# Dealing out the row-maximum work of a causal attention by unit instead of evenly by step

**Trace summary.** The page is one execution under the profiler, slowest core; times in us unless marked ns, Lnnn a source line. Parts: engine busy times, 40 slices in busy tenths (PEclk is TensorE's granted clock), DMA queues, the critical chain, the costliest instruction groups (busy, mean ns, idle before and its releaser), DMA issues.

```text
span 3953.6 us, 56617 instructions
## 1 busy us (share of the span) xinstructions
PE 3576.0 (90%) x21016; PEld 1456.4 (37%) x21016; DVE 2735.0 (69%) x4469; ACT 2141.6 (54%) x2536; POOL 2383.8 (60%) x1270
## 2 busy tenths in 40 slices
PE   4867888888888899879999999999999999999999
PEld 1331222222222244434444444444444444444443
DVE  5748888888888635766666766666666666676742
ACT  3647888888888843654444444444444444444422
POOL 4214565656565402117788888888888788889800
PEclk7967999999999989969999999999999999999999
DMA  2022002001000100600100110001011010012100
GB/s 77 25 82 45 1 1 34 1 10 25 1 1 1 50 5 20 254 13 24 29 27 28 29 30 28 27 27 28 28 29 29 28 29 27 27 53 70 30 0 5
DMA packets 74012, 126.31 MB, mean 32 GB/s; under 512 B 9861, under 2 KB 26319, under 8 KB 73071
## 3 DMA queue, kind: packets, MB, share of 16 engines
q1 hardware_dynamic: 73744, 122.70, 11.0%
HBM read 88.03 MB, written 34.64 MB: 31 GB/s over the span
## 4 chain that ended last, share of the span: by engine, by line
PE 51%; DVE 4%; ACT 2%; issue 1%; DMA 0%; SPq 0%; DVEq 0%; ACTq 0%
PE PS L2167 19%; PE PS L2141 11%; PE PS L2096 6%; PE PS L2154 5%; PE PS L2114 3%; DVE att_top_piece L2345 2%; DVE att_k_lo L2359 2%; ACT att_k_hi L2259 1%; PE PS L328 1%; PE PS L336 1%; PE PS L329 1%; PE PS L2125 0%; PE PS L2107 0%; PE PS L314 0%; PE PS L2119 0%
## 5 line engine op out<-in xcount | busy, mean ns | idle before, releaser
L2005 POOL TENSOR_TENSOR att_total<-att_total,att_prob 128x1024 f32<-128x1024 f32 x597 | 1544.5, 2587 | 353.3 <-ACT att_prob L2279 305.1
L2279 ACT ACTIVATE att_prob<-PS 128x1024 f32<-128x1024 f32 x816 | 791.1, 1022 | 1006.5 <-PE PS L2154 1006.5
L2345 DVE TENSOR_REDUCE att_top_piece<-PS 128x1 f32<-128x512 f32 (+1 forms) x1586 | 988.0, 665 | 348.7 <-PE PS L2096 338.9
L1659 DVE TENSOR_REDUCE att_top_piece<-PS 128x1 f32<-128x512 f32 (+1 forms) x1485 | 926.6, 664 | 145.3 <-PE PS L1422 131.2
L1580 ACT ACTIVATE att_prob<-PS 128x1024 f32<-128x1024 f32 (+2 forms) x912 | 865.2, 1004 | 170.4 <-PE PS L1454 169.7
L2167 PE MATMUL PS<-att_prob,att_vals 128*64 128x512 f32 x3264 | 792.8, 606 | 3.7 <-issue 2.5
L1422 PE MATMUL PS<-cross_Kstack,cross_Qmax 49*128 49x512 bf16 (+1 forms) x1664 | 324.9, 391 | 185.0 <-DVE att_top_piece L1659 169.4
L1476 PE MATMUL PS<-att_prob,cross_Vst 128*32 128x512 f32 x3264 | 446.5, 609 | 0.4
L1342 POOL TENSOR_TENSOR att_stage<-att_stage,att_run 128x512 f32<-128x512 f32 x150 | 191.5, 1277 | 418.2 <-ACT att_stage L1559 418.2
L2096 PE MATMUL PS<-att_k_hi,att_q_hi 64*128 64x512 f32 (+1 forms) x1664 | 385.6, 461 | 61.8 <-DVE att_top_piece L2345 61.2
L1422 PEld LDWEIGHTS PS<-cross_Kstack,cross_Qmax 49*128 49x128 bf16 x1664 | 93.5, 94 | 686.1 <-DVE att_top_piece L1659 508.8
(11 more groups left out here) (293 smaller groups left out, 3302.1 us busy)
## 6 DMA issues: line engine op xcount, KB each, us to landing
att_vals<-values SPq DMA_DIRECT2D x192, 256.0 KB, 2.6
values<-att_prob SPq DMA_DIRECT2D x14, 1024.0 KB, 4.1
values<-cross_Vall SPq DMA_DIRECT2D x10, 1024.0 KB, 4.2
cross_Kstack<-kparts SPq DMA_DIRECT2D x36, 204.0 KB
f_w<-in_f_w SPq DMA_DIRECT2D x24, 256.0 KB, 3.5
kparts<-att_prob SPq DMA_DIRECT2D x42, 128.0 KB, 1.9
att_vals<-values SPq DMA_DIRECT2D x16, 192.0 KB, 2.3
k_ctxT<-in_ctxT SPq DMA_DIRECT2D x1, 2448.0 KB
```

Source lines behind the costliest of these rows:

```text
L1659: dve.tensor_reduce(top_piece[:, n % 2, s * QT + qt, c:c + 1], PS[:, banks[item][s], 0:w], AX, ALU.max).then_inc(dve_freed, 1)
L2005: pool.tensor_tensor(so_far, so_far, prob[0:rows, j % RING, :, :], ALU.add).then_inc(summed, 1)
L2279: act.activation(prob[:, j % RING, :, :].rearrange("p a b -> p (a b)"), PSf[:, b:b + 2 * HALF], ACT.Exp, scale=scale).then_inc(exped, 1)
L2345: dve.tensor_reduce(top_piece[:, n % 2, s * QT + qt, c:c + 1], PS[:, bank_of(item, s), 0:w], AX, ALU.max).then_inc(dve_freed, 1)
```

**Timings so far.**

| | before |
|---|---|
| median of three runs | 3953.86 us |
| profiled execution, its own time | 3955.31 us |
| span of the profile | 3953.6 us |
| TensorE matmul busy | 3576.0 us (90%) |
| VectorE busy | 2735.0 us (69%) |
| ScalarE busy | 2141.6 us (54%) |
| GpSimd busy | 2383.8 us (60%) |

**Reference program.**

```python
def _L0_attn_ref(x, w_q, w_k, w_v, w_o):
    q = _split_heads(jnp.einsum('bsd,ed->bse', x, w_q))
    k = _split_heads(jnp.einsum('bsd,ed->bse', x, w_k))
    v = _split_heads(jnp.einsum('bsd,ed->bse', x, w_v))
    scores = jnp.einsum('bhqd,bhkd->bhqk', q, k) / jnp.sqrt(jnp.asarray(HEAD_DIM, dtype=x.dtype))
    causal = jnp.tril(jnp.ones((s, s), dtype=bool))
    scores = jnp.where(causal[None, None], scores, -jnp.inf)
    probs = jax.nn.softmax(scores, axis=-1)
    out = jnp.einsum('bhqk,bhkd->bhqd', probs, v)
    ...
x = x + _L0_attn_ref(_layernorm(x, axis=-1), ...)
x = x + _L0_xattn_ref(...)
x = x + _L0_ffn_ref(...)
x = x + _L1_attn_ref(...)
x = x + _L1_xattn_ref(...)
x = x + _L1_ffn_ref(...)
```

**Modification.** The causal attention no longer has a pacing of its own. Before, its goal after step j (the number of m items taken) was the smaller of 8 + 3 (j + 1) and 16 + 2 (j + 1). Now the formula of the other attention holds for both: at the end of unit n all items of unit n + 1 and a lead have been taken, and the steps of the unit share what that asks for evenly. The lead of the causal case is now 4, 8 and then 12 items, instead of a constant 4 that was not used for the steps. For `att1` nothing changes.

```diff
     def lead(n):
-        return 4 if causal else (6 if n >= 1 else 0)
+        return min(12, 4 + 4 * n) if causal else (6 if n >= 1 else 0)
...
     ends = [len([i for i in maxima if i[1] <= n]) for n in range(UNITS)]
     taken = ends[0] + lead(0)
     first = maxima[:ends[0]] + [("t", 0)] + maxima[ends[0]:taken]
-
-    per_step, LEAD = len(maxima) // STEPS, 16
     plan, turned = [], 1
     for j in range(STEPS):
         n, i = steps[j][0], j - base[steps[j][0]]
         count = base[n + 1] - base[n]
         before = ends[n] + lead(n)
         goal = ends[n + 1] + lead(n + 1) if n + 1 < UNITS else len(maxima)
-        goal = before + -(-(goal - before) * (i + 1) // count)
-        if causal:
-            goal = min(len(first) - 1 + (per_step + 1) * (j + 1), LEAD + per_step * (j + 1))
-        goal = max(taken, min(len(maxima), goal))
+        goal = max(taken, min(len(maxima), before + -(-(goal - before) * (i + 1) // count)))
         items = []
         while taken < goal:
             items.append(maxima[taken])
```

**Predicted.** Neither VectorE nor TensorE alone was the limit; the balance inside a pair of units counted. Even 10.9 us plus odd 9.4 us made 20.3 us, 3 us more; five and a half pairs gave 16.5 us, so 3970 us, range 3958 to 3983.

**After the run.** Run time went up by 0.85%.

The change made the kernel slower: 3985.13 us (median of four runs, 3981.13 to 3987.61) against 3951.4 us (the three runs of before and a fourth, of 3943.63 us), a ratio of 1.0085 with a 95% interval from 1.0069 to 1.0100. That is 33.7 us more, twice the 16.5 us forecast, and 2 us above the top of the range.

A forecast was written before the change was run, and what follows sets the result against it.

The forecast's parts named there:

- its sum for one pair, 20.3 us: One even and one odd unit in the causal attention: 10.9 us plus about 9.4 us, 3 us more than before.
- the even stretch at 10.9 us: Two steps of an even unit, 7.27 us before: VectorE's 9.6 us of work plus about 1.3 us lost at the ring.
- That nothing but the order counts: Causal attention, about 170 us of the span: nothing is added or removed, 96 maximum items are only dealt out otherwise.
- the tail (units 14 and 15): End of the causal stage: no maxima left there before or after, and its chain unchanged.
- VectorE's work in the even stretch, put at 9.6 us: Eight items there: 5.1 us for 512-wide reductions, 3.9 us for the diagonal ones, 0.6 us of small work.
- 1.3 us lost at the ring of three banks: Even stretch: about 1.3 us of waiting on top of VectorE's work, estimated from the waits before.
- The odd stretch at 9.4 us: Four steps of an odd unit, 10.11 us before: sheds TensorE's share of four items, 0.7 to 1 us.
- Five and a half pairs at the full price: Units 2 to 13, the first pair hardly shifted: 3 us more a pair, 16.5 us in all.
- The way to the other side: Causal attention: TensorE sets the pace, twelve items of lead let engines slide past each other, 3950 us; same given 0.15.

**Why the prediction had the direction and half the size.**

The main cause of the measured 33.7 us: the loop works through pairs of units, an even one of two steps and an odd one of four. A pair has twelve maximum items (TensorE computes a block of scores, VectorE takes the row maxima out of PSUM), and eight of the twelve were put into the two steps of the even unit. That makes VectorE's queue the limit there (busy 10.99 of 14.21 us), while it idles in the four odd steps (busy 3.23 of 10.16 us), and the waits that this gives TensorE bring its clock from 2.4 down to 1.2 GHz for about 13.5 us of a pair of 24.4 us. The pair grew from 17.38 us to 24.37 us. With TensorE's waits filled by repeated score matmuls, which kept the clock up, the same dealing took 21.74 us a pair: of the 7.0 us, up to 4.4 us are the dealing and at least 2.6 us the clock. (The repeats cost something themselves: with six in place of four the pair took 22.20 us, 0.46 us more. If the first four cost in proportion, 0.9 us, the split is some 3.5 us each, an estimate.) The whole kernel with four repeats took 3966.8 us, 18.3 us less than without them; that is about half of the loss, given back by work that computes nothing.

The step of the prediction that failed is its sum for one pair, 20.3 us. It left TensorE's clock out, a term put at nothing, which was worth 2.6 us or more, and it sized the even stretch at 10.9 us where it took 12.16 us with the clock held.

Lengths of the pairs of units in us, from the first exp of one even unit to that of the next:

| units | before | after | after, with six repeated matmuls ahead of an item |
|---|---|---|---|
| 2, 3 | 21.9 | 25.6 | 22.1 |
| 4, 5 | 17.3 | 24.7 | 22.2 |
| 6, 7 | 17.4 | 24.4 | 22.2 |
| 8, 9 | 17.4 | 25.8 | 22.2 |
| 10, 11 | 17.4 | 24.8 | 22.2 |
| 12, 13 | 19.4 | 28.7 | 23.6 |
| sum | 110.7 | 154.0 | 134.4 |

Point by point:

- That nothing but the order counts, and that the loss lies in the causal attention: right. The stage ended 40.5 us later: 43.3 us from the six pairs, 3.3 us gained in the two units ahead of them (unit 2 began at 83.87 us instead of 87.17 us), and 0.5 us in the tail. The 6.8 us between this and the measured 33.7 us were given back by the unchanged rest of the program. In the two profiles, whose spans differ by 32.4 us, that is 8.1 us, and 5.8 us of them lie before the end of the second attention, where the kernel before had more of the slow clock (its last 36.2 us at a mean of 0.86, the same matmuls after in 32.0 us at 1.00). The change was not shown to cause this. Without this and the 3.3 us the miss would have been larger: the six pairs alone grew by 43.3 us against the 16.5 us forecast. The prediction that the tail (units 14 and 15) would not change was right.
- VectorE's work in the even stretch, put at 9.6 us: too small. It was busy 10.99 us there, 10.37 us in the run with the clock held. The sum left out that the last and widest diagonal item taken in the odd unit is still being reduced when the even unit begins (in the trace after, unit 4 begins with its first exp at 109.50 us, and VectorE works at that item until 110.8 us).
- 1.3 us lost at the ring of three banks: too small. It was 3.2 us after (10.99 of 14.21 us busy) and still 1.8 us at full clock (10.37 of 12.16 us). The likely reason is that with two items a step TensorE's value and score matmuls stand between the items, and with four there is less other work to put between them. So the even stretch, forecast at 10.9 us, took 12.16 us at full clock (with the repeats in it) and 14.21 us as it was.
- The odd stretch at 9.4 us: right at full clock (9.58 us), wrong in the kernel after (10.16 us), since it starts at 1.2 GHz.
- TensorE's clock: missing from the sum altogether. The rows before showed 1.00 in the pair that was read (units 6 and 7), and the sum took that level for given, though its own outcome (TensorE waiting through 3 us more of each pair) was a reason to doubt it, and so was the same profile: in units 2 and 3 the clock fell before the change too (0.62 in unit 3), and that pair took 21.9 us instead of 17.4 us. After the change it fell in each of the six pairs, and a batch of value matmuls that took 1.06 us took 1.94 us. The Trainium skill, in TensorE: Matmul & The Clock Gate, section "HAM oscillation — how this bites in real kernels", describes this shape: waits inside a loop let the clock fall, and the loop pays for it in every round. In that the trace agrees, though the waits here, of 1.2 us at most for a matmul, are shorter than those of the example there. By the arithmetic of that page of the Trainium skill, half of the slow time, the 0.72 mean clock over 24.37 us (13.6 us slow) would cost 6.8 us a pair, an estimate. The run with the clock held puts it at 2.6 us, or some 3.5 us with the repeats' own cost taken off; a likely reason is that at full clock TensorE would wait for VectorE in part of that time. The measurement decides.
- Five and a half pairs at the full price: about right; all six paid, the first 3.7 us and the others 7.0 to 9.3 us.
- The way to the other side, that a lead of twelve items lets the engines slide past each other: wrong. In this code TensorE takes its items in program order and a ring of three banks holds one and a half items, so it can't run ahead into the next step. How far ahead the items were taken from mattered little: the far lead at two items a step took 3944.01 us (ratio 0.9988), and the new dealing with the old lead of four items 3979.29 us (ratio 1.0073), with 24.40 us for the same pair.

**What to carry to other kernels.**

Where two engines are both some 80% busy in a stretch, the order in which work is dealt to them can cost without any work being added (here up to 4.4 us on a pair of 17.4 us at full clock): put the filler of one engine evenly over the steps, not by whatever loop it belongs to, and count the stretches separately, each by the engine that limits it, with the ring's idle time added once nothing else fills it. A deeper lead in the list didn't smooth this here, where the instruction order is fixed and the buffers are few. When a forecast says that TensorE will wait more, price its matmuls at the lower clock too, before and behind the waits, and give the range the width of that; one run with matmuls that compute nothing in the waits tells the two roughly apart. Read more than one round of the loop for its clock: the round chosen here was one without a fall, and the profile before had rounds with one.

**What the runs showed of the hardware.**

The clock fell without any long idle time of TensorE: in the kernel after, ahead of a fall at 114.8 us, it was busy 7.37 of 10.8 us, and none of its matmuls waited more than 1.2 us for VectorE from the start of that even stretch to the fall. The clock came back in the odd stretch, at 128.3 us, after TensorE had been busy 11.61 of 13.50 us at the lower clock. Adding work made the kernel faster: with 24 matmuls more in a pair TensorE was busy 17.40 us against 18.98 us, and with 36 more 18.66 us, still less than with none. Dealing the items evenly did not rule a fall out: with two a step and the far lead, pairs of the same work took 16.57 us at a clock of 1.00 and 21.39 us at 0.84.
